# V and K on both partition halves by GpSimd copies in place of SyncE transfers

**Trace summary.** The page is one execution under the profiler, slowest core; times in us unless marked ns, Lnnn a source line. Parts: engine busy times, 40 slices in busy tenths (PEclk is TensorE's granted clock), DMA queues, the critical chain, the costliest instruction groups (busy, mean ns, idle before and its releaser), DMA issues.

```text
span 9413.1 us, 190363 instructions
## 1 busy us (share of the span) xinstructions
PE 7665.0 (81%) x58476; PEld 5316.4 (56%) x58476; DVE 4925.7 (52%) x11555; ACT 3525.0 (37%) x9207; POOL 3219.1 (34%) x8100
## 2 busy tenths in 40 slices
PE   8977799777997779977799777997779977799777
PEld 5645566455665556655566555665556655566555
DVE  3465544655446464464544646446454464544645
ACT  1144521445214452144521445214452144521445
POOL 2333433334333343333433334333343333333334
PEclk9988899889998889988899888998899988899889
DMA  2113222132212222222221222212222122222222
GB/s 97 63 30 50 50 85 63 29 51 51 85 63 35 46 54 81 63 36 46 58 77 63 35 46 56 79 63 40 42 64 71 63 43 39 60 74 63 42 41 66
DMA packets 804174, 531.59 MB, mean 56 GB/s; under 512 B 564688, under 2 KB 761488, under 8 KB 798800
## 3 DMA queue, kind: packets, MB, share of 16 engines
q1 hardware_dynamic: 803152, 519.13, 23.1%
HBM read 102.76 MB, written 67.63 MB: 18 GB/s over the span
## 4 chain that ended last, share of the span: by engine, by line
PE 47%; issue 17%; DVE 15%; DMA 7%; POOL 4%; ACT 4%; SPq 3%; DVEq 2%; POOLq 1%; ACTq 0%
PE PS L620 11%; PE PS L680 7%; DVE arena L1224 4%; DMA kv_rows<-arena 4%; DVE arena L1137 4%; PE PS L637 3%; PE PS L660 3%; PE PS L769 3%; PE PS L834 3%; PE PS L865 2%; PE PS L825 2%; PE PS L900 2%; DVE SM L1347 2%; POOL arena L558 2%; ACT arena L1078 2%
## 5 line engine op out<-in xcount | busy, mean ns | idle before, releaser
L969 ACT ACTIVATE arena<-PS 128x128 f32<-128x128 f32 (+5 forms) x4160 | 1551.0, 399 | 2032.5 <-PE PS L620 597.1
L558 POOL COPY arena<-arena 64x129 f32 x6144 | 1526.6, 291 | 1769.0 <-PE PS L871 1240.0
L620 PE MATMUL PS<-arena 128*128 128x256 f32 x6144 | 1360.1, 380 | 45.1 <-DMA arena<-arena 44.7
L1137 DVE COPY arena<-PS 64x260 f32<-64x260 f32 (+2 forms) x1272 | 634.2, 515 | 1305.2 <-PE PS L620 527.1
L498 POOL TENSOR_TENSOR arena<-arena 128x512 f32<-128x512 f32 x768 | 804.4, 1069 | 1494.5 <-PE PS L620 1476.9
L620 PEld LDWEIGHTS PS<-arena 128*128 128x128 f32 x6144 | 1158.6, 190 | 268.1 <-issue 95.7
L1137 DVE COPY arena<-arena 64x129 f32 x4096 | 795.7, 256 | 778.8 <-issue 476.5
L805 PE MATMUL PS<-arena 64*64 64x192 f32 x8192 | 684.0, 384 | 628.6 <-DVE arena L1137 307.0
L1224 DVE RECIPROCAL arena<-arena 128x512 f32<-128x512 f32 x256 | 857.6, 3350 | 115.5 <-ACT arena L1017 114.1
L1347 DVE TENSOR_REDUCE SM<-PS 128x1 f32<-128x384 f32 x1024 | 570.6, 557 | 561.6 <-issue 478.6
L1078 ACT ACTIVATE arena<-PS,SM 128x384 f32<-128x384 f32 x1024 | 594.1, 580 | 627.2 <-DVE SM L1347 584.6
(11 more groups left out here) (100 smaller groups left out, 10016.3 us busy)
## 6 DMA issues: line engine op xcount, KB each, us to landing
arena<-arena SPq DMA_DIRECT2D x1792, 128.0 KB, 3.2
arena<-arena SPq DMA_DIRECT2D x768, 144.5 KB
BUF<-in_x SPq DMA_DIRECT2D x18, 2048.0 KB, 12.1
kv_rows<-arena SPq DMA_DIRECT2D x256, 130.0 KB, 5.2
arena<-kv_rows SPq DMA_DIRECT2D x256, 130.0 KB
out<-BUF SPq DMA_DIRECT2D x64, 512.0 KB, 2.6
arena<-in_taps SPq DMA_DIRECT2D x96, 288.0 KB, 3.7
W<-in_w SPq DMA_DIRECT2D x2, 768.0 KB, 5.8
```

The lines of the kernel that those rows point to most:

```text
L558: last = pool.tensor_copy(G[p % GD][0:D, j // 3, j % 3, :], KVB[0:D, bass.ds(off, KVW)])
L620: last = nc.tensor.matmul(bank(i)[:, a * 256:(a + 1) * 256], lhsT=TW[n % 2][:, a * CH + k * P:a * CH + (k + 1) * P], rhs=src[:, k // 2:k / ...
L969: return nc.scalar.activation(o, i, ACT.Copy)
L1137: return nc.vector.tensor_copy(o, i)
```

**Old kernel.**

| what | us |
|---|---|
| median of 3 runs (lowest, highest) | 9423.38 (9405.14, 9429.84) |
| the profiled execution | 9415.03 |
| its span | 9413.1 |
| TensorE busy in it | 7665.0 |
| VectorE, ScalarE, GpSimd busy | 4925.7, 3525.0, 3219.1 |

**Computes.**

```python
qb = qr.mean(axis=3); kb = kr.mean(axis=3)
_, lut = jax.lax.top_k(einsum('bhnd,bhmd->bhnm', qb, kb), T)       # 6 key blocks of each query block
kg, vg = kr, vr taken at lut
o_s = softmax(qr @ kg^T * D**-0.5) @ vg                             # sparse part
c_q, c_k = softmax(q, axis=-1), softmax(k, axis=-1)                 # features
kvb  = einsum('bhmkd,bhmke->bhmde', c_kr, vr); ksum = c_kr.sum(axis=3)
comp = 1 - one_hot(lut)                                             # blocks that were not chosen
o_l = (c_q @ (comp @ kvb)) / (c_q . (comp @ ksum) + EPS)            # linear part
o = o_s + (o_l @ proj_lw.T + proj_lb);  x = x + out_w @ o
```

**Modification.** ScalarE writes V of a token tile straight into `KVB`, with no buffer `VN`: both halves of the tile go to the even slot of their block pair, so that the lower partitions hold the even block and the upper partitions the odd one. GpSimd then copies, in the same token step, each half's V to the other half's odd slot (two copies of 64 x 128 values), and three steps later K of four blocks from the lower to the upper partitions (two copies of 64 x 128 values). On the upper partitions the two blocks of a pair thus stand in swapped slots; VectorE flips the lowest bit of the chosen indices 3 to 5 (one instruction for an image) before they become offsets. The 16 V and 8 K transfers of a head, the buffer, its column of ones, and the waits on them are gone. The three gathering engines wait for GpSimd's last copy (`s_kv2`) instead. SyncE keeps kv_out, kv_in and the q transfers, the first two q transfers now at j = 3. GpSimd gets more waits: on its own copies of the step before, on its own multiplication, and on ScalarE's store of the turned K.

The diff without the semaphores' names and the like waits of VectorE and ScalarE:

```diff
+        twos = KVB.rearrange("p (t w n) -> p t w n", w=2, n=KVW)
-        VN = [tokens.take(8 * D1) for _ in range(2)]
...
 SyncE, token steps of a head:
-                        def k_to_upper(j):
-                            sp.wait_ge(s_tbe, hd * TP + 2 * j + 2)
-                            sp.dma_start(kvb[D:P, 8 * j:8 * j + 8, 0:D],
-                                         kvb[0:D, 8 * j:8 * j + 8, 0:D]).then_inc(s_kd[j % 2], 16)
-                        for gr in range(4):
-                            sp.wait_ge(s_raw, hd * TP + 4 * (gr + 1))
...
-                            for u in range(2):
-                                for side in range(2):
-                                    sp.dma_start(blocks[D * side:D * (side + 1), :, u, D:2 * D],
-                                                 v[D * u:D * (u + 1)]).then_inc(s_vd[gr % 2], 16)
-                            for j in range(max(0, 2 * gr - 2), 2 * gr if gr < 3 else 8):
-                                if j >= 2:
-                                    kv_in(j - 2)
-                                k_to_upper(j)
-                                if j == 7:
-                                    q_to_upper(0)
-                                    q_to_upper(1)
-                                kv_out(j)
+                        for j in range(8):
+                            if j >= 2:
+                                kv_in(j - 2)
+                            if j == 3:
+                                q_to_upper(0)
+                                q_to_upper(1)
+                            kv_out(j)
                         kv_in(6)
                         kv_in(7)
 GpSimd, token steps:
-                            if h:
-                                pool.wait_ge(s_o, hd * NP)
-                                settle(pool)
-                            for s in range(2):
-                                last = pool.memset(VN[s]...[:, :, D:D1], 1.0)
-                            last.then_inc(s_ones, 1)
+                            def k_to_upper(p):
+                                pool.wait_ge(s_tbe, hd * TP + p + 1)
+                                settle(pool)
+                                for w in range(2):
+                                    last = pool.tensor_copy(twos[D:P, 2 * p:2 * p + 2, 1 - w, 0:D],
+                                                            twos[0:D, 2 * p:2 * p + 2, w, 0:D])
+                                last.then_inc(s_kv2, 1)
                             for p in range(TP):
...
                                 pool.wait_ge(s_rc, hd * TP + p + 1)
+                                if p >= 1:
+                                    pool.wait_ge(s_v2, 2 * (hd * TP + p))
+                                if p >= 4:
+                                    pool.wait_ge(s_kv2, hd * TP + p - 3)
+                                settle(pool)
                                 pool.tensor_tensor(feat, feat, rc..., ALU.mult).then_inc(s_nrm, 1)
+                                pool.wait_ge(s_nrm, hd * TP + p + 1)
+                                settle(pool)
+                                for side in range(2):
+                                    here, there = slice(D * side, D * (side + 1)), slice(D - D * side, P - D * side)
+                                    pool.tensor_copy(twos[there, 2 * p:2 * p + 2, 1, D:2 * D],
+                                                     twos[here, 2 * p:2 * p + 2, 0, D:2 * D]).then_inc(s_v2, 1)
+                                if p >= 3:
+                                    k_to_upper(p - 3)
+                            for p in range(TP - 3, TP):
+                                k_to_upper(p)
-                            pool.wait_ge(s_tbe, (hd + 1) * TP)
-                            for k in range(2):
-                                pool.wait_ge(s_vd[k], (hd + 1) * 128)
+                            pool.wait_ge(s_kv2, (hd + 1) * TP)
 TensorE, turn(p):
-                                                                rhs=vn[rows, t * D1:(t + 1) * D1],
+                                                                rhs=twos[rows, 2 * p + u, 0, D:KVW],
 ScalarE, token step p:
-                                if p % 4 == 0 and p >= 8:
-                                    act.wait_ge(s_vd[p // 4 % 2], hd * 128 + 64 * (p // 8))
-                                copy(vn[:, 2 * (p % 4):2 * (p % 4) + 2, 0:D], ps[:, :, 2, :]).then_inc(s_raw, 1)
+                                copy(twos[:, 2 * p:2 * p + 2, 0, D:2 * D], ps[:, :, 2, :]).then_inc(s_raw, 1)
 VectorE, once for an image:
+                    upper = lambda tile: tile.rearrange("p (h k) -> p h k", h=NH)[:, :, 3:6]
+                    order.after(copy(IDXF, IU))
+                    order.after(nc.vector.tensor_scalar(upper(IU), upper(IU), 1, None, ALU.bitwise_xor))
                     nc.vector.tensor_scalar(IDX, IU, float(KVW), None, ALU.mult).then_inc(s_idx, 1)
-                    order.after(copy(IDXF, IU))
```

More of the change, by code:

```diff
@@ L273, in build @@
         s_tbe = sem("qk_stored")
-        s_vd = [sem(f"v_spread{i}") for i in range(2)]
-        s_ones = sem("ones_set")
-        s_kd = [sem(f"k_in_upper_half{i}") for i in range(2)]
+        s_v2 = sem("v_in_both_halves")
+        s_kv2 = sem("kv_in_both_halves")
         s_kvd = sem("kv_of_blocks_stored")
@@ L531, in _ @@
                             hd, hl = b * NH + h, h % 2
-                            if h:
-                                pool.wait_ge(s_o, hd * NP)
+                            def k_to_upper(p):
+                                pool.wait_ge(s_tbe, hd * TP + p + 1)
                                 settle(pool)
-                            for s in range(2):
-                                last = pool.memset(VN[s].rearrange("p (t n) -> p t n", t=8)[:, :, D:D1], 1.0)
-                            last.then_inc(s_ones, 1)
+                                for w in range(2):
+                                    last = pool.tensor_copy(twos[D:P, 2 * p:2 * p + 2, 1 - w, 0:D],
+                                                            twos[0:D, 2 * p:2 * p + 2, w, 0:D])
+                                last.then_inc(s_kv2, 1)
                             for p in range(TP):
@@ L737, in turn @@
                                     pe.wait_ge(s_idx, b + 1)
-                                    pe.wait_ge(s_ones, hd + 1)
                                 if p >= 2:
@@ L745, in turn @@
                                 sg = SG[p % 3]
-                                vn = VN[p // 4 % 2]
                                 for u in range(2):
@@ L752, in turn @@
                                 for u in range(2):
-                                    t, j = 2 * (p % 4) + u, 2 * (p % 2) + u
+                                    j = 2 * (p % 2) + u
                                     for odd in range(2):
@@ L1046, in _ @@
                                 act.wait_ge(s_qp, hd * TP + p + 1)
-                                if p % 4 == 0 and p >= 8:
-                                    act.wait_ge(s_vd[p // 4 % 2], hd * 128 + 64 * (p // 8))
                                 sg = SG[p % 3].rearrange("p (u s d) -> p u s d", u=2, s=4)
                                 ps = PS[:, p % 2, 0:6 * D].rearrange("p (u s d) -> p u s d", u=2, s=3)
-                                vn = VN[p // 4 % 2].rearrange("p (t n) -> p t n", t=8)
                                 copy(sg[:, :, 0:4:2, :], ps[:, :, 0:2, :])
-                                copy(vn[:, 2 * (p % 4):2 * (p % 4) + 2, 0:D], ps[:, :, 2, :]).then_inc(s_raw, 1)
+                                copy(twos[:, 2 * p:2 * p + 2, 0, D:2 * D], ps[:, :, 2, :]).then_inc(s_raw, 1)
                                 if p >= 3:
@@ L1097, in store_complements @@
                                          PS[0:D, 4 + r, :].rearrange("p (e n) -> p n e", e=8)).then_inc(s_kqa, 1)
-                            act.wait_ge(s_tbe, (hd + 1) * TP)
-                            for k in range(2):
-                                act.wait_ge(s_vd[k], (hd + 1) * 128)
-                                act.wait_ge(s_kd[k], (hd + 1) * 64)
+                            act.wait_ge(s_kv2, (hd + 1) * TP)
                             act.wait_ge(s_ir[hl], (b * 2 + hp + 1) * 16)
@@ L1146, in _ @@
             MOMENTS = 6
-            DVE_N = 2 * MOMENTS + 4 + 4 * NCH + 3 + 7
+            DVE_N = 2 * MOMENTS + 4 + 4 * NCH + 3 + 8
             mv = MV.rearrange("p (k s) -> p k s", k=KT)
@@ L1374, in store_complements @@
                                     last.then_inc(s_kqd, 1)
-                            dve.wait_ge(s_tbe, (hd + 1) * TP)
-                            for k in range(2):
-                                dve.wait_ge(s_vd[k], (hd + 1) * 128)
-                                dve.wait_ge(s_kd[k], (hd + 1) * 64)
+                            dve.wait_ge(s_kv2, (hd + 1) * TP)
                             dve.wait_ge(s_ir[hl], (b * 2 + hp + 1) * 16)
```

2 lines of the change are left out of this document (removed).

**Forecast.** It took seams where TensorE waits for the relay behind V and K transfers as the stall to shorten: 9.1 - 0.8 - 0.5 = 7.8 us a head, 32 heads, less 2, is 248 us, giving 9170 us, range 9010 to 9335.

**Outcome.** The edit saved 2.4% of the run time.

The changed kernel took 9197.77 us in the median of 4 runs (9182.84 to 9212.53), the kernel before 9419.77 (9405.14 to 9429.84): a ratio of 0.9761, 95% interval 0.9739 to 0.9782. The forecast was 9170, the range 9010 to 9335. The profiled execution of after took 9182.84 us, that of before 9415.03, so the profiles differ by 232 us.

The account below looks back on a forecast made before the run.

Parts of the forecast that it names:

- The seam: TensorE's stall between a head's last turn and block products L834: L834 starts 9.1 us earlier, bounds 4.5 to 10.5.
- the prediction's own signs of being wrong: Listed signs: two token steps above 5.9 us, copies of 0.5, L805 released late by GpSimd, kv_out still taking 5 us.
- the two l: Times for kv_out(5) and kv_out(7) to land, in the relay before L834: taken as 4.2 us each, bounds 3.5 to 6.5.
- Another sign: Sign of being right, before L834: a new wait of some 4 us, released by kv_rows.
- The cover of the gathers: In the seam: GpSimd's gathers let the scores of p = 1 end near 742.4, 3.9 us ahead of L834.
- The token steps: Loss per head: 0.8 us from VectorE's odd subtraction meeting V copies, 0.5 us for steps where GpSimd misses the pace.
- GpSimd's pace: GpSimd's occupancy in a token step: 2.39 us against a step of 2.45, so the pace holds.
- The upper bound of 3.16: Dear end of GpSimd's token step in us: 11.4 us a head lost there, launch 99 us slower, 9514.
- both rivals: GpSimd bounds token steps or relay stays slow, 9279 or 9315, chance 0.20; GpSimd's copies or waits dear, slower than before, 0.11.
- the break-even: Token step of 2.97 us, from which the token steps lose more than the seam gives.
- The attention steps: Steps behind L834: they start from the same state as before; no cost was charged.
- The clock's rival: Shorter seam keeps the granted clock up, L834 takes 4.9 us instead of 7.99, 4.1 us more a head: 9040; chance 0.12.

Follow-up runs that it names:

- The wait put last: Changed kernel with GpSimd's wait for VectorE's inverse moved behind its other waits, right ahead of its multiplication; 9157.03 us, ratio 0.9725 to the kernel before.
- The doubled copies: Changed kernel with GpSimd's V copies made twice: 9271.65 us, ratio 0.9836; with V and K copies made twice: 9484.82 us, 1.0068.
- the busy seam: Changed kernel with 14 unread products of 128x512 a head put into the seam's idle time; 9345.99 us, ratio 0.9919 to the kernel before.
- both orders together: Changed kernel with the inverse as GpSimd's last wait and kv_out(j) issued ahead of kv_in(j-2); 9145.83 us, ratio 0.9715 to the kernel before.

**Why the prediction was right.**

**The seam** was to give 9.1 us a head; it gave 9.08 in the head that was worked out and 9.9 in the median of the heads. The terms were less exact than their sum. Against the last turn's end, kv_out(5) went out at -2.63 (reckoned -2.35) and took 3.67 us (4.2); the gap to kv_out(7) was 0.39 (0.7), kv_out(7) took 5.05 (4.2), kv_in(7) 4.26 (3.93). Sum 11.11 with the 0.35 to TensorE, reckoned 11.03. That the sum came out to 0.1 us is luck: 1.1 us of errors one way met 1.2 the other. The relay's transfers became faster, as the views of kv_out over the whole launch show (us from issue to landing, L400 of before, then L399 of after):

```profile
DMA to landing us min/median/max: 3.1/5.2/6.9
```

```profile
DMA to landing us min/median/max: 2.8/3.5/5.2
```

But the kv_out that is on the path, the last one, lies at the long end with its 5.05 us, near the 5.17 of before; in the median of the heads it takes 4.74 us where it took 5.46. So one of the prediction's own signs of being wrong, a kv_out that still takes 5 us, did appear on the path, and the seam's forecast held because the other l and the gap were shorter. The mean of the two l, 4.36, was near the 4.2 taken between the rows. Another sign needs care: the prediction called the wait of L834 for the relay new, but the earlier trace rows show 1.69 us of it before.

**The cover of the gathers** held with less to spare: L833 waited 2.82 us for the relay behind the second scores, where 3.9 were reckoned. GpSimd's last K copy ends when it was to (729.03 + 1.94 = 730.97, 1.7 us after the last turn), but the first gather starts 1.89 us after it, where the prediction had only the 0.68 us between two gathers. The prediction also read the stretch of the earlier trace rows as one without VectorE and ScalarE; VectorE's last store lies in it, which changes nothing in the sum.

**The token steps** were to cost 1.3 us a head and cost 1.4. The size was right by luck and the reason wrong. The prediction put 0.8 on V copies in the way of the odd subtraction. What it missed is that the waits on GpSimd's own copies lie between the inverse and the multiplication: it counted them as GpSimd's occupancy and not as a delay of what VectorE is locked out by. The wait put last showed that. In the medians from turn to turn, the first turn that waits for a store takes 0.66 us more, five others 0.04 each and the last 0.21.

**GpSimd's pace** was reckoned at 2.39 us of 2.45; 2.28 of 2.47 was measured, 2.17 of it GpSimd's own. Copies at 0.25 to 0.29 us were right, the waits on an own instruction with 0.17 us too. (The upper bound of 3.16 took the copies at 0.29, not at the far bound of 0.61 that the prediction names beside it; with 0.61 it would have been 4.4.) The doubled copies bear out the direction of both rivals, not their price: at 2.85 us a step the token steps grew by 4.1 us a head, where 16 steps would make 6.1, since the first steps keep their length, and the seam shrank by 1.7; by the medians 74 us against after. At 3.19, above the break-even, the kernel is slower than before.

**The attention steps** were to cost nothing, since they start from the same state, and in the profiled executions took 39 us more. That is the term by which 9170 was too low; the seam, with 24 us more than the 291 reckoned, took part of it back. In every trace the heads with more time at the low clock have the longer attention stage: in before 0.33 us more for each us at the low level, in after 0.29 (32 heads each, correlation 0.98 and 0.97). Two neighbouring heads of after, from the end of L833 to the head's end (windows; the granted clock is the third figure from the end):

```profile
2893.00:2979.00 86.00, 69.94 (x874) 46.37 (x873) 52.20 (x180) 52.95 (x147) 41.73 (x168) 0.80 0.05 12
3041.00:3118.00 77.00, 60.82 (x875) 39.83 (x873) 49.09 (x180) 53.03 (x147) 42.05 (x168) 0.96 0.06 13
```

The same work takes 9 us less where the mean clock is 0.96 instead of 0.80. After has 122 us more at the low level in this stage than before (563.0 against 440.8), which at 0.29 to 0.33 makes 35 to 40 us: the whole 39. The products put into the seam moved both at a like rate, 0.31 and 0.27. Whether the change causes the longer low clock is open. The other profiles with a short seam and no filling lie between 391 and 598 us, and executions of one and the same kernel differ as much: both orders together ran between 9106.9 and 9190.1 us at a granted clock of 0.928 to 0.914.

**The clock's rival** is out by the trace: the clock did not stay up. Windows of after in the head shown above:

```profile
758.00:760.00 2.00, 2.00 (x23) 1.12 (x18) 1.15 (x5) 1.14 (x4) 1.47 (x6) 0.52 0.00 0
760.00:762.00 2.00, 1.82 (x37) 1.17 (x33) 1.48 (x6) 1.58 (x5) 1.25 (x6) 1.00 0.00 0
```

It is back at 1.00 at 760, 19.6 us after L833 began, where before it came back 14.6 us after the earlier trace rows; this head is one of the long ones, the medians are 15.1 and 14.7. Even had it stayed up, L833 would have given nothing, as the busy seam showed.

**What to carry to other kernels.**

A stall that the view of waits puts at 16 us is worth the distance by which the next thing that is late moves forward: here 9.9 us, because a relay through memory holds the products that follow. When an engine's step gets new waits, ask where in the step they stand: three of them ahead of an instruction that locks out another engine cost 38 us a launch, and all the rest of GpSimd's new work some 8. And work out what an idle engine has to spare in its step before giving it more: GpSimd looked idle for three quarters of the step before, and after the change had 0.3 us left, little more than one copy.

**What was not expected of the hardware.**

The 130 products of 64 x 64 take 8.0 us at a granted clock of 0.50 and nearly the same, 7.95, where it was 1.00 for the larger part; with weights side by side 7.27 at 0.50. A subtraction of VectorE that meets GpSimd's multiplication ends 0.28 to 0.29 us behind it, whether it started 0.09 or 0.32 us into it. A copy of 64 x 128 values from one partition half to the other costs GpSimd what one within a half costs, 0.29 us alone and some 0.25 in a row. A product of 128 x 512 in fp32 leaves two records in the trace and takes 0.92 us at the high clock; the eight records of a row of L805 are likewise four products.
